# Scores and values of an attention block computed in one tiling of TensorE, with VectorE taking only the maximum of most score rows

**Trace summary.** How to read it: one execution, slowest core, us unless ns; L and a number is a source line. 1 busy time by engine, 2 the same in 40 slices (tenths; PEclk the granted TensorE clock), 3 DMA queues, 4 the chain that set the end, 5 groups by cost and what they waited for, 6 DMA issues and landing times. The chain is left out here.

```text
span 1559.9 us, 52409 instructions
## 1 busy us (share of the span) xinstructions
PE 1455.5 (93%) x20997; PEld 897.5 (58%) x20997; DVE 1392.4 (89%) x1971; ACT 933.4 (60%) x1555; POOL 516.7 (33%) x490
## 2 busy tenths in 40 slices
PE   6799999999999999999999999999999999874677
PEld 3356656566666565665665656666656565552565
DVE  7599999999999999999999999999999999997996
ACT  4466666666666666666666666666666666652342
POOL 4312232223222322123222322232223322456865
PEclk8799999999999999999999999999999999997897
DMA  6444444444444443444444444444444444410000
GB/s 191 110 102 102 109 118 105 100 106 111 104 108 103 104 104 92 94 109 107 101 104 113 116 101 100 106 114 108 100 98 106 100 96 93 99 29 1 7 20 28
DMA packets 90237, 148.95 MB, mean 95 GB/s; under 512 B 22208, under 2 KB 35712, under 8 KB 90192
## 3 DMA queue, kind: packets, MB, share of 16 engines
q1 hardware_dynamic: 88208, 143.43, 39.0%
q0 software_dynamic: 1840, 4.52, 0.9%
q10 hardware_dynamic: 144, 0.39, 0.1%
HBM read 9.85 MB, written 4.19 MB: 9 GB/s over the span
## 5 line engine op out<-in xcount | busy, mean ns | idle before, releaser
L696 ACT ACTIVATE scores<-scores,low 128x1024 f32<-128x1024 f32 x512 | 587.5, 1148 | 301.0 <-DVE low L729 301.0
L729 DVE CUSTOM_DVE_ANT_0 scores<-s_ps,strip 128x1024 f32<-128x1024 f32 x512 | 619.1, 1209 | 131.3 <-PE s_ps L841 118.0
L739 DVE STREAM_TRANSPOSE p_turned<-scores 128x1024 f32<-128x1024 f32 x512 | 634.9, 1240 | 0.0
L841 PE MATMUL s_ps<-k_set,q_set 64*128 64x512 f32 x2048 | 534.3, 629 | 14.2 <-DVE low L729 7.4
L859 PE MATMUL o_ps<-p_turned,v_set 32*64 32x256 f32 x16384 | 517.6, 380 | 11.5 <-ACT y_out L681 11.5
L859 PEld LDWEIGHTS o_ps<-p_turned,v_set 32*64 32x64 f32 x16384 | 372.0, 132 | 214.1 <-issue 110.8
L604 POOL TENSOR_TENSOR y_out<-y_out,row_inv 128x512 f32<-128x512 f32 x128 | 133.1, 1040 | 725.9 <-ACT y_out L681 725.9
L841 PEld LDWEIGHTS s_ps<-k_set,q_set 64*128 64x128 f32 x2048 | 172.6, 188 | 216.2 <-issue 130.9
L607 POOL TENSOR_TENSOR x_sb<-x_sb,y_out 128x512 f32<-128x512 f32 x128 | 164.5, 1285 | 10.1
L819 PEld LDWEIGHTS o_ps<-wout_gated,o_t 128*128 128x128 f32 x1024 | 119.1, 191 | 50.2 <-issue 47.2
L826 PE MATMUL o_ps<-hT,w_pair 128*128 (+1 forms) x512 | 130.0, 397 | 7.6 <-issue 6.0
(11 more groups left out here) (115 smaller groups left out, 715.5 us busy)
## 6 DMA issues: line engine op xcount, KB each, us to landing
v_set<-v_stage SPq DMA_DIRECT2D x1024, 64.0 KB, 2.0
q_set<-stage SPq DMA_DIRECT2D x128, 256.0 KB, 3.7
h_unit<-hT SPq DMA_DIRECT2D x32, 512.0 KB, 3.3
k_set<-stage SPq DMA_DIRECT2D x128, 128.0 KB, 3.7
x_sb<-x_in SPq DMA_DIRECT2D x4, 512.0 KB, 6.9
corner_up<-bias_t SPq DMA_DIRECT2D x1, 2048.0 KB, 10.1
corners<-corner SPq DMA_DIRECT2D x1, 2048.0 KB, 7.5
strip<-corners POOLq DMA_DIRECT2D x16, 128.0 KB, 2.9
```

The source lines that it names most:

```text
L696: nc.scalar.activation(scores[:, r, :], scores[:, r, :], ACT.Exp, scale=-1.0, bias=low[:, r:r + 1], accum_out=row_sum[:, i:i + 1]).then_in ...
L729: nc.vector.tensor_tensor_reduce(out=scores[:, r, :], in0=s_ps[:, s % 2, :], in1=strip[a][:, first:first + T], scale=-1.0, scalar=BIG, op0 ...
L739: nc.vector.transpose(p_turned[:, run, i % QT, :], scores[:, i % SCORE_RING, :]).then_inc(turned, 1)
L841: last = nc.tensor.matmul(s_ps[:, t % 2, h * HALF:(h + 1) * HALF], q_set[a][rows, qt * P:(qt + 1) * P], k_set[a][rows, :], start=True, sto ...
```

**Timings so far.**

| | us |
|---|---|
| measured time, median of 3 (1561.41 to 1562.61) | 1562.38 |
| the profiled execution, its own time | 1561.68 |
| its span in the profile | 1559.9 |
| TensorE (PE) busy | 1455.5 (93%) |
| VectorE (DVE) busy | 1392.4 (89%) |
| ScalarE (ACT) busy | 933.4 (60%) |
| GpSimd (POOL) busy | 516.7 (33%) |

**Reference program.**

```python
h = layernorm(x) * (1 + ca) + sa
scores = einsum('bhid,bhjd->bhij', q, k) * 64 ** -0.5
rel = arange(t)[None, :] - arange(t)[:, None] + (t - 1)
scores = scores + rel_bias[rel].transpose(2, 0, 1)[None]   # 255 distances, clipped outside
attn = softmax(scores, axis=-1)
out = einsum('bhij,bhjd->bhid', attn, v)
x = x + ga * (out @ w_out.T)
x = x + gb * ffn(layernorm(x) * (1 + cb) + sb)
```

**Modification.** The score matmuls are cut to the size of the value matmuls, 32 rows by 64 columns of the array with 256 columns streamed. The 64 dimensions of a head are laid out as two sets of 32 on the same partitions, and accumulated. Scores of a step use two of the four groups of 32 rows, the values of an earlier run use the other two in the same step, four matmuls of one and four of the other in turn; halfway through a run they swap. Each step has at most one piece at its end, each with whole PSUM banks. For the tiles whose bias is one value along each row (6 of 8) VectorE takes only the maximum of the scores in PSUM, and the exponential reads PSUM itself; the other two tiles of a run are biased as before. The exponential now runs in the same step as the bias and the transpose one step later (before: one step and two steps later), the ring of score tiles in SBUF has two places, and for the plain tiles the scores wait for the exponential of two steps before.

```diff
-SCORE_RING = 4
-EXP_LAG = 1
-T_LAG = 2
+SCORE_RING = 2
+SLOTS = 2
+T_LAG = 1
 QUAD = 32
 QUADS = P // QUAD
 KEY_BLOCKS = T // QUAD
+SIDE = QT // 2
 RUN_COLS = QT * QUAD
-
-
-PV_STEPS = {2: (1, 0, 5), 4: (1, 5, 18), 6: (1, 18, 32), 10: (0, 0, 5), 12: (0, 5, 18), 14: (0, 18, 32)}
-
-PIECES = ((0, "v", 0, 0), (0, "v", 1, 0), (0, "q", 0, 1), (2, "y", 0, -1), (2, "y", 1, -1),
-          (8, "q", 1, 1), (8, "k", 0, 1), (8, "k", 1, 1), (10, "y", 2, -1), (10, "y", 3, -1))
-FIRST_PIECES = (("q", 0), ("q", 1), ("k", 0), ("k", 1))
-
-EVICT_STEP = {("v", 0): 0, ("v", 1): 1, ("q", 0): 1, ("y", 0): 2, ("y", 1): 2, ("q", 1): 8, ("k", 0): 9, ("k", 1): 9,
-              ("y", 2): 10, ("y", 3): 10}
-O_STEP = {7: 1, 15: 0}
+CHUNK = HALF // 2
+PHASE = QT // 2
+
+PLAIN = QT - CORNER // P
+
+
+PV_FIRST = 2
+FIRST_QUADS, LAST_QUADS = 0, 1
+
+
+PIECES = ((0, "v", 1, 1, 0), (2, "y", 0, 2, -1), (4, "q", 0, 2, 1), (6, "q", 1, 0, 1), (8, "k", 0, 1, 1),
+          (10, "y", 1, 2, -1), (12, "k", 1, 2, 1), (14, "v", 0, 0, 1))
+FIRST_PIECES = (("q", 0, 2), ("q", 1, 0), ("k", 0, 1), ("k", 1, 3), ("v", 0, 2))
+
+LAST_Y = {STEPS + PV_FIRST: 0, STEPS + PV_FIRST + PHASE + 1: 1}
 INVERT_STEP = {2: 1, 10: 0}
-DRAIN = 12
-Y_BUFFERS = 2
+DRAIN = 13
...
+def multiplied_at(u, s):
+
+    if s >= STEPS + PV_FIRST:
+        part = s - STEPS - PV_FIRST - 1
+        return [(pair, part, 2 * u + 1) for pair in range(2)] if 0 <= part < PHASE else []
+    a, t = s // QT, (s - PV_FIRST) % QT
+    run = 2 * u + a - (1 if s % QT >= PV_FIRST else 2)
+    if isinstance(run, int) and run < 0:
+        return []
+    return [(t // PHASE, t % PHASE, run)]
...
+        q_set = [sbuf(f"q_set{a}", [P, 2, HALF]) for a in range(2)]
+        k_set = [sbuf(f"k_set{a}", [P, 2, HALF]) for a in range(2)]
         v_set = [sbuf(f"v_set{a}", [P, QUADS, QT, DH]) for a in range(2)]
 
-        s_ps = ctx.enter_context(nc.psum_tensor("s_ps", [P, 2, T], F32))
+        s_ps = ctx.enter_context(nc.psum_tensor("s_ps", [P, SLOTS, T], F32))
         o_ps = ctx.enter_context(nc.psum_tensor("o_ps", [P, QUADS, 512], F32))
-        regions = [o_ps[:, 2 * r:2 * r + 2, RUN_COLS:2 * RUN_COLS] for r in range(2)]
...
+                def place_q(n, a):
+                    sync.wait_ge(qk_staged, 4 * n + 2)
+                    sync.sem_inc(sync_passed, 1)
+                    if not (isinstance(n, int) and n == 0):
+                        sync.wait_ge(scored, 4 * (STEPS * n - (QT if a == 0 else 0)))
+                    for quad in range(QUADS):
+                        for dims in range(2):
+                            src = stage[DH * a + QUAD * dims:DH * a + QUAD * dims + QUAD, 0, :]
+                            dst = q_set[a][QUAD * quad:QUAD * quad + QUAD, dims, :]
+                            if quad < 2:
+                                src = src.rearrange("p (c k) -> p c k", c=4)[:, 0:4:3, :]
+                                dst = dst.rearrange("p (c k) -> p c k", c=2)
+                            else:
+                                src = src[:, HALF // 2:HALF // 2 + HALF]
+                            sync.dma_start(dst, src).then_inc(q_placed[a], 16)
+
+                def place_k(n, a):
                     sync.wait_ge(qk_staged, 4 * n + 4)
                     sync.sem_inc(sync_passed, 1)
+                    for quad in range(QUADS):
+                        half = quad % 2
+                        for dims in range(2):
+                            sync.dma_start(k_set[a][QUAD * quad:QUAD * quad + QUAD, dims, :],
+                                           stage[DH * a + QUAD * dims:DH * a + QUAD * dims + QUAD, 1,
+                                                 half * HALF:(half + 1) * HALF]).then_inc(k_placed[a], 16)
...
-                    i = s - EXP_LAG
-                    if live(u, i) and i < STEPS:
-                        act.wait_ge(biased, g - EXP_LAG + 1)
-                        r = i % SCORE_RING
-                        i %= STEPS
-                        if i % QT == 0 and live(u, s - EXP_LAG - STEPS):
-                            act.wait_ge(inverted, 2 * (u - 1) + i // QT + 1)
-                        nc.scalar.activation(scores[:, r, :], scores[:, r, :], ACT.Exp, scale=-1.0,
-                                             bias=low[:, r:r + 1], accum_out=row_sum[:, i:i + 1]).then_inc(exped, 1)
-                    run = run_at(u, s, O_STEP)
-                    if run:
-                        act.wait_ge(pv_done, run[1] + 1)
-                        nc.scalar.activation(
-                            o_t[:, :, :].rearrange("p t (q c) -> p q t c", q=QUADS),
-                            o_ps[:, :, 0:RUN_COLS].rearrange("p q (t c) -> p q t c", c=QUAD),
-                            ACT.Copy).then_inc(o_t_done, 1)
-                    for place, what, i, n in evictions_at(u, s):
-                        evict(place, what, i, n, regions[region_of(u, place)], pieces_before(u))
+                    if s < STEPS:
+                        act.wait_ge(biased, g + 1)
+                        r = s % SCORE_RING
+                        if s % QT == 0 and live(u, s - STEPS):
+                            act.wait_ge(inverted, 2 * (u - 1) + s // QT + 1)
+                        plain = s % QT < PLAIN
+                        nc.scalar.activation(scores[:, r, :], s_ps[:, s % SLOTS, :] if plain else scores[:, r, :],
+                                             ACT.Exp, scale=1.0 if plain else -1.0, bias=low[:, r:r + 1],
+                                             accum_out=row_sum[:, s:s + 1]).then_inc(exped, 1)
+                    for pair, part, run in multiplied_at(u, s):
+                        if part == PHASE - 1:
+                            act.wait_ge(pv_done[pair], 4 * run + 4)
+                            nc.scalar.activation(
+                                o_t[:, :, 2 * QUAD * pair:2 * QUAD * (pair + 1)].rearrange("p t (q c) -> p q t c", q=2),
+                                o_ps[:, 2 * pair:2 * pair + 2, 0:RUN_COLS].rearrange("p q (t c) -> p q t c", c=QUAD),
+                                ACT.Copy).then_inc(o_t_done[pair], 1)
...
+                        dve.wait_ge(scored, 4 * g + 4)
                         dve.sem_inc(dve_passed, 1)
-                        first = min((QT - 1 - qt) * P, CORNER)
-                        nc.vector.tensor_tensor_reduce(
-                            out=scores[:, r, :], in0=s_ps[:, s % 2, :], in1=strip[a][:, first:first + T],
-                            scale=-1.0, scalar=BIG, op0=ALU.add, op1=ALU.min,
-                            accum_out=low[:, r:r + 1]).then_inc(biased, 1)
+                        if qt < PLAIN:
+
+                            nc.vector.tensor_reduce(low[:, r:r + 1], s_ps[:, s % SLOTS, :], axis=AX.X, op=ALU.max,
+                                                    negate=True).then_inc(biased, 1)
+                        else:
+                            first = min((QT - 1 - qt) * P, CORNER)
+                            nc.vector.tensor_tensor_reduce(
+                                out=scores[:, r, :], in0=s_ps[:, s % SLOTS, :], in1=strip[a][:, first:first + T],
+                                scale=-1.0, scalar=BIG, op0=ALU.add, op1=ALU.min,
+                                accum_out=low[:, r:r + 1]).then_inc(biased, 1)
                     i = s - T_LAG
                     if live(u, i) and i < STEPS:
                         dve.wait_ge(exped, g - T_LAG + 1)
                         run = (i % STEPS) // QT
                         if i % QT == 0 and live(u, i - STEPS):
-                            dve.wait_ge(pv_done, 2 * (u - 1) + run + 1)
+                            for pair in range(2):
+                                dve.wait_ge(pv_done[pair], 4 * (2 * (u - 1) + run + 1))
                         nc.vector.transpose(p_turned[:, run, i % QT, :],
                                             scores[:, i % SCORE_RING, :]).then_inc(turned, 1)
...
+                def score(a, qt, slot, chunk, dims):
+                    high = PV_FIRST <= qt < PV_FIRST + PHASE
+                    column = (qt - PV_FIRST if high else (qt if qt < PV_FIRST else qt - PHASE)) * P
+                    for half in range(2):
+                        quad = 2 * high + half
+                        rows = slice(QUAD * quad, QUAD * quad + QUAD)
+                        for side in range(2):
+                            at = column + DH * side
+                            first = half * HALF + chunk * CHUNK
                             last = nc.tensor.matmul(
-                                region[:, r, :], w_pair[:, ("q", "k").index(what), :],
-                                hT[:, bass.ds((n % B) * T + i * HALF + r * RUN_COLS, RUN_COLS)],
-                                start=True, stop=True)
-                    last.then_inc(piece_written, 1)
-
-                def score(u, t):
-                    g = STEPS * u + t
-                    a, qt = t // QT, t % QT
-                    if t % QT == 0:
```

(156 more changed lines are left out.)

180 lines of the change are left out of this document (96 added, 84 removed).

**Estimate beforehand.** TensorE was taken as the bound, busy 45.39 of 45.60 us a unit. Saving 167 us on scores and values, less 70 us for tiling breaks, left about 97 us: 1465 us predicted, range 1400 to 1535 us.

**After the run.** The kernel now needs 30.6% more time.

The changed kernel takes 2039.82 us (median of 4 runs, 2035.9 to 2043.79) against 1562.49 us: a ratio of 1.306, with a 95% interval of 1.303 to 1.309. It is 477 us slower, where 97 us less were forecast.

A forecast was written before the change was run, and what follows sets the result against it.

The forecast's parts named there:

- its one saving, 167 us: Scores and values on TensorE: 32,768 instructions at 27 ns take 885 us instead of 1052 us, 167 us less.
- the round trip of a PSUM tile: Scores 2.0 us, two further 1.15 us, about 0.4 us reads and signals: 4.7 us held against two steps of 5.3 us.
- took back 70 us: Tiling breaks at eight pieces a unit: up to 113 us over 32 units, half to two thirds counted, 70 us.
- the 0.44 us to fill and drain: TensorE's value batches before the change: each batch pays about 0.44 us besides 27 ns per added instruction.
- The maximum was put at 1.15 us: VectorE, 12 maxima a unit: 1.15 us each, estimated from the 1.21 us pass replaced; 13.8 of 38.8 us.
- A stretch of 45.60 us: Kernel before: taken as one unit, with TensorE busy 45.39 us of it and VectorE at 41.64 us.
- the 42.6 us: Forecast length of a changed unit, about 42.6 us, with VectorE's 38.8 us below it.
- The strongest way to slower: Scores and values not side by side on TensorE: 35 ns an instruction, 1150 us, kernel near 1660 us; slower overall 0.13.

**Why the prediction was wrong.**

The main cause of the measured outcome, 2039.8 us against 1562.5 us, is that TensorE stops at places that the forecast did not look at, above all between units (a unit is one pass of the loop, 16 score tiles). Before the change it was idle for 0.2 us a unit of 41.6 us, after it for 10.5 us of 57.5 us, and behind each stop between units it ran at half clock. The largest single piece is the jump back to the head of TensorE's loop: with that loop written out the kernel took 169 us less. The forecast priced none of these stops, and its one saving, 167 us, was not there either.

1. **The jump between units, put at nothing.** The scores went from 4 to 32 matmul instructions a step, and a unit of TensorE's loop from 1280 to 2160 matmuls and weight loads. The loop no longer stays in the instruction store: 342 instruction packets were moved instead of 28, and after each jump back TensorE stood still for 4.1 us on average (3.7 us where k was not late) and then ran at half clock for 7 to 10 us. The two steps at the boundary took 14.0 us where two regular ones take 5.3 us. With TensorE's loop written out, so that it never jumps, the kernel took 1870.7 us, 169 us less. With the loop kept, but cut to about 1140 instructions by leaving out half of the scores and values (and three quarters of the placements), 25 packets were moved, none of them in the middle twenty units, and those steps took 5.3 us; at about 1650 instructions it was 278 packets and 12.8 us. So it is the length of the loop that makes the jump dear. The Trainium skill (Runtime: NRT & Kernel Launch, "Instruction fetch mechanics") states that TensorE's store holds 2048 instructions and is refilled in blocks of 256, 16 KiB, and that a taken branch whose target is outside the current window of two such pages stalls for a fetch. The size of the packets agrees (5.60 MB / 342 = 16.4 KB). The sizes do not: the loop of about 1280 matmuls and loads is five blocks long and jumped with no packet and no gap, and the one of about 1650, some 1700 with the waits and branches that the trace shows, was already fetched anew.

2. **Transfers behind it.** SyncE has 65 transfers to issue in a unit instead of 41, and k of the next unit lands 1.4 to 4.6 us after TensorE's last instruction. Alone this was mostly hidden behind the jump (with a quarter of the placements the kernel took 2014.4 us, 25 us less); with the loop written out it was what kept a gap of 1.95 us, and with both gone the gap was zero.

3. **A copy behind an exponential.** The forecast said that evictions on ScalarE would "sometimes break" the round trip of a PSUM tile, and gave that no price. What stopped TensorE in four steps of every unit was a copy, but not on that round trip: the projection at the end of those steps waits for the copy of the finished values, which stood behind an exponential. These steps lose 6.4 us a unit. With that copy put first they lose 2.5 us, and the kernel took 1904.8 us, 135 us less.

4. **The saving itself was not there.** The step that carried the forecast was that 32,768 small instructions at 27 ns take 885 us instead of 1052 us. The rate within an unbroken stretch was right: one instruction starts every 27 ns, so scores and values do run side by side. But the sum took the streams as broken by eight projections a unit alone, and took back 70 us for them. In the kernel with the three repairs (loop written out, copy first, a quarter of the placements), at full clock, the streams stand in 14 separate stretches a unit, eight ended by a projection and six by a wait for the exponential; the kernel before had four. With the 0.44 us to fill and drain that the forecast read from the batches of the kernel before, 14 stretches add 6.2 us to 1024 x 27 ns = 27.6 us, an estimate of 33.8 us. Measured there, scores and values keep TensorE busy 33.1 us a unit (union of both groups over twenty units), which is 32.3 ns an instruction, against 31.7 us before; with the pieces, 43.0 us against 41.4 us. Over 32 units the term of 167 us less was in truth about 44 us more. The 1052 us were also too high a start, since the two groups overlap: the union of 31.7 us over 32 units is 1015 us. The Trainium skill (TensorEngine Tiling (Array Packing), "Key Properties") states that changing the tiling mode drains the engine; the kernel before has such changes too, so this rule alone does not tell the two kernels apart, and no run here measures that drain by itself.

5. **VectorE was not relieved.** The maximum was put at 1.15 us and took 1.225 us, as long as the pass with the bias that it replaces (1.209 us; the next pass starts at the same time as its accumulator read of 0.083 us). VectorE is busy 38.2 us a unit, 37.8 before. With a ring of two tiles in SBUF it also waits 0.25 to 0.33 us a step for its own transpose, which makes a regular step 2.63 us; four places took a further 48 us off, on top of the three repairs. Exponentials from PSUM were not to blame for the long steps: with all tiles biased as before, on top of the three repairs, the kernel took 1736.1 instead of 1721.4 us.

6. **The unit was mis-sized.** A stretch of 45.60 us was taken for a unit. A unit was 41.59 us, so the 42.6 us that were forecast as a gain were already a loss of 1 us a unit. The strongest way to slower, that the small matmuls do not overlap, was the wrong one: they do, and the loss came from the gaps around them.

With the three repairs the kernel takes 1721 us, and 1674 us with four ring places. Of the 112 us left against the kernel before, about 90 are 1.6 us a unit of more TensorE work and 1.3 us more of its idle time (44.5 us less 43.0, against 0.2 before). Most of the rest lies in the first unit, which takes 58 us with the change, in this kernel too, and 39 us before: from 47 to 95 us TensorE is granted 0.50 of its clock there, and 0.83 in the kernel before. No run was made on that. With two score tiles in PSUM TensorE cannot gather a lead for the step in which y (2.05 us) and a stream (1.95 us) come one behind the other, 4.0 us. That it is these two places that forbid the lead is argued, not tried.

**What to carry to other kernels.**

Cutting matmuls into smaller tiles multiplies instructions: count what one pass of TensorE's loop then holds and look at the instruction packets of the page, because a loop that outgrows the store pays at every jump, and pays again at half clock. Take a rate from an unbroken stretch only for a stretch that will stay unbroken, and start from the union of overlapping groups, not from their sum. Where a buffer has two places, go through the order of every engine for the step with the longest piece: an average that fits says nothing of a copy queued behind an exponential.

**What was not expected of the hardware.**

- TensorE's loop jumped without a gap at about 1280 and at 1140 matmuls and weight loads a pass (28 and 25 instruction packets in all) and was fetched anew at about 1650 (278 packets, a gap of 2.99 us) and 2160 (342 packets, 4.14 us, and 3.71 us without late transfers). Written out, it fetched 275 packets with no gap from it.
- A gap of 3.6 to 4.8 us at full clock was followed by a granted clock of 0.50 (the 1.2 GHz level) for 7 to 10 us; with a gap of 1.95 us at the boundary the clock averaged 0.99.
- On VectorE a maximum over 128x1024 float32 from PSUM takes 1225 ns, and the pass that adds the bias, copies and reduces takes 1209 ns. Leaving work out of a pass did not shorten it.
- An exponential of 128x1024 takes 1115 ns from PSUM and 1149 ns from SBUF.
